# First gathering pass of a graph network: two buffers of edge sums and two banks of typed products in place of one and four

### What is the reference?

```python
x = x + _L0_gnn_ref(h, edge_index, ...)      # GCN: sum over edges of (h @ W), scaled, plus b
h = jnp.maximum(_layernorm(x, axis=-1), 0.0)
x = x + _L1_gnn_ref(h, ...)                  # in it, for each of 4 edge types r:
    m = m + mask * (xj @ W[r])               # typed products
    out = jax.ops.segment_sum(m * edge_weight[:, None], dst, ...)
```

### What was edited?

`agg` becomes two tensors used by turns, the typed products use two banks by turns instead of four, and TensorE's wait ahead of the sums of group g asks for the vector additions of group g-2 and before, where it asked for those of group g-1. PSUM stays full.

```diff
-        agg = [ps("agg", [P, GN], F32)] * 2
+        agg = [ps(f"agg{p}", [P, GN], F32) for p in range(2)]
         pT = [ps(f"pT{k}", [P, GH], F32) for k in range(H)]
...
-        y = Typed(sc, w.typed[0], ([0, 1, 2, 3], [0] * J))
+        y = Typed(sc, w.typed[0], ([0, 1], [0] * J))
...
                 def ahead(g, par, gi):
-                    pe.wait_ge(s_x, g + 2)
+                    pe.wait_ge(s_x, g + 1)
                     e.sums(pe, rc, g, par, gi, fresh=True)
```

### Where does the old version spend its time?

The page is one execution under the profiler, slowest core; times in us unless marked ns, Lnnn a source line. Parts: engine busy times, 40 slices in busy tenths (PEclk is TensorE's granted clock), DMA queues, the critical chain, the costliest instruction groups (busy, mean ns, idle before and its releaser), DMA issues. The chain is left out here.

```text
span 6436.1 us, 107275 instructions
## 1 busy us (share of the span) xinstructions
PE 5224.9 (81%) x25435; PEld 3704.6 (58%) x25435; DVE 4180.8 (65%) x15185; ACT 2915.4 (45%) x6519; POOL 4528.9 (70%) x4402
## 2 busy tenths in 40 slices
PE   6888888356799989997787999899967767776776
PEld 4555555245566645545555888566656656665665
DVE  8999999467566544446666999699833434434454
ACT  5666666268577722224443222377723323331000
POOL 4888888733677577757776777577667767776776
PEclk9999999778899999998888999999977877877787
DMA  1000000066699978877885666699844444445665
GB/s 42 3 3 3 3 3 3 3 219 247 238 363 364 354 267 309 309 284 258 283 281 205 225 229 230 224 331 329 316 133 143 145 125 143 144 144 156 188 188 163
DMA packets 355634, 1222.99 MB, mean 190 GB/s; under 512 B 102862, under 2 KB 110432, under 8 KB 329908
## 3 DMA queue, kind: packets, MB, share of 16 engines
q1 hardware_dynamic: 216724, 982.46, 42.1%
q0 software_dynamic: 138784, 239.18, 15.1%
HBM read 597.10 MB, written 623.29 MB: 190 GB/s over the span
## 5 line engine op out<-in xcount | busy, mean ns | idle before, releaser
L732 POOL DMA_INDIRECT gath<-table_a,slots_fwd x1323 | 1280.8, 968 | 489.0 <-issue 364.5
L732 POOL DMA_INDIRECT gath<-typed,slots_fwd x882 | 854.0, 968 | 375.0 <-issue 234.7
L732 POOL DMA_INDIRECT gath<-table_b,slots_fwd x882 | 846.4, 960 | 323.6 <-issue 253.3
L283 POOL DMA_INDIRECT meta_fwd<-pay_fwd,idx x400 | 490.8, 1227 | 184.5 <-issue 183.6
L283 POOL DMA_INDIRECT meta_rev<-pay_rev,idx x400 | 490.4, 1226 | 121.9 <-issue 121.9
L732 POOL DMA_INDIRECT gath<-table_b,slots_rev x441 | 441.2, 1000 | 165.5 <-issue 134.1
L457 ACT ACTIVATE hotw<-hotc,part_fwd 125x128 bf16<-125x128 bf16 x1200 | 393.9, 391 | 342.5 <-DVE hotc L368 341.0
L827 PE MATMUL gcn_agg<-gcn_onehot,gath 128*128 128x128 f32 x1568 | 309.5, 320 | 244.4 <-DMA gath<-table_a,slots_fwd 122.9
L478 PE MATMUL p_weights<-hot,hotw 125*128 125x392 bf16 x2400 | 467.5, 331 | 17.7 <-ACT hotw L457 2.0
L1811 ACT ACTIVATE gcn_h<-gcn_hb,dinv 128x128 f32<-128x128 f32 x784 | 239.7, 388 | 457.6 <-DVE gcn_hb L1787 451.0
L827 PEld LDWEIGHTS gcn_agg<-gcn_onehot,gath 128*128 128x128 f32 x1568 | 237.7, 206 | 356.7 <-issue 338.0
(11 more groups left out here) (317 smaller groups left out, 12716.3 us busy)
## 6 DMA issues: line engine op xcount, KB each, us to landing
typed<-gcn_first_tab SPq DMA_DIRECT2D x49, 2048.0 KB
typed<-rgcn_first_tab SPq DMA_DIRECT2D x49, 2048.0 KB
gate_sums<-gate_out_u SPq DMA_DIRECT2D x49, 1024.0 KB
gated_u<-gate_sums SPq DMA_DIRECT2D x49, 1024.0 KB, 7.2
table_a<-dense_a SPq DMA_DIRECT2D x49, 512.0 KB, 2.6
x_state<-dense_x SPq DMA_DIRECT2D x49, 512.0 KB, 3.6
gcn_first_xt<-x_state SPq DMA_DIRECT2D x49, 512.0 KB
x_state<-gcn_first_xo SPq DMA_DIRECT2D x49, 512.0 KB
```

Of the source, the lines that this page charges most:

```text
L283: pool.indirect_dma_start(m.meta[s][:, :], bass.IndirectOffsetOnAxis(ap=idx[:, at:at + 1], axis=0), pay[s][:, c * UN + u, :], None).then_i ...
L732: pool.indirect_dma_start(self.m.gath[par][k][:, :], None, self.table, bass.IndirectOffsetOnAxis(ap=at, axis=0)).then_inc(self.s_gath[par] ...
```

### What were the times without the change?

| what | value |
|---|---|
| time, median of 3 | 6441.49 us (6438.59 to 6445.54) |
| profiled execution, its own time | 6437.86 us |
| its span | 6436.1 us |
| first and last matmul of typed products in the pass | 1687.3 us and 2254.0 us |
| a copy of a product (ScalarE) | 568 / 586 / 591 ns, least, median, most |
| PE busy over the whole span | 81% |
| ScalarE busy over the whole span | 45% |

### What was expected?

PE (466.32 of 480 us busy) and DMA (share 0.98) were taken as nearly full together; a loop through copy 5 adds 0.8 to 1.16 us over 48 repeats, 40 to 56 us, taken as 50: 6491 us, range 6468 to 6516.

### What happened to the run time?

Slower: a run takes 0.59% more time than it did.

The changed kernel took 6480.05 us (median of 8 runs, 6476.2 to 6483.15), the kernel before 6440.95 us beside it (median of 8, 6437.46 to 6451.25): a ratio of 1.0059, 95% interval 1.0048 to 1.007, so 39 us slower.

What follows compares the result with a forecast made beforehand.

Steps and rivals of the forecast that it cites:

- The second buffer of sums removes a wait that ends nothing: TensorE's wait ahead of the sums: no row shows it waiting for the vector addition, so a second buffer moves nothing earlier.
- Product 7 ends 1.16 us later, a period near 12.5 us: Second half of a step: product 7 waits for copy 5, ends at 2014.65 us, and delays sums and next statistics.
- two banks just keep pace in the first half of a step: First half of a step: two banks of typed products suffice, so no loss was reckoned there.
- The sum, 50 us from a span of 40 to 56: Whole pass: 0.8 to 1.16 us lost per repeat over 48 repeats, with 50 us taken, giving 6491 us.
- what DMA gives back: Transfers in the pass: DMA drops below its limit and returns some of its waits; no separate size given.
- The lower end: Loss over the pass against the average step of 11.66 us: 0.8 us a step, 40 us over 48 repeats.
- The upper end: Loss over the pass against the sampled step of 11.3 us: 1.16 us a step, 56 us over 48 repeats.
- Some of its waits: The forecast's words for the part of its waits that DMA returns once below its limit; no size given.
- The rival, DMA holds the pass and hides the bank wait: Pass held by DMA at 0.98 share, bank wait hidden in slack: about 6435 us; chance of faster 0.04.

### Why was the prediction right, and where one term was too large?

The forecast was 6491 us in a range of 6468 to 6516, slower with a chance of 0.86. The kernel took 6480.05 us, 39 us more than before.

**The main cause, shown.** A group has eight typed products, 0 to 7, and copy j is ScalarE's copy of product j out of its bank. With two banks, product 6 can't start before copy 4 has emptied its bank, nor product 7 before copy 5, and ScalarE comes late to both: copy 4 stands behind the root of the next group's statistics and a copy of the transposes, copy 5 behind copy 4 and two ReLUs. TensorE works in order, so the next sums wait too, and the next statistics need those sums. That closes a loop of about 12.5 us. Two banks with nothing else changed took 6481.6 us, the full loss. The same two banks with the root moved behind copy 4 and the ReLUs behind copy 5 took 6446.2 us beside 6444.5 us for the kernel before: no loss that the runs can show (ratio 1.0001, 0.9992 to 1.0011). Three banks, where product 7 needs only copy 4 and product 6 copy 3, took 6445.2 us, also none. How much of the loss is the root's place and how much the ReLUs' stays open, as both were moved at once.

Two things that the Trainium skill states on its page "PSUM — Partial Sum Buffer" bear on this. By its section "Summary: rules for kernel authors" a bank is guarded by a semaphore when another engine reads it; the changed kernel does so, and its trace has the load of weights of product 7 at 2010.19 us, 0.05 us after the end of copy 5 at 2010.14. By its section "Engine vs sequencer instructions" matmuls start and complete in program order and ScalarE's queue is first in, first out; the trace agrees, with the sums at 2011.16 us behind product 7, and copy 5 at 2009.57 us behind the two ReLUs that started at 2008.79.

**"The second buffer of sums removes a wait that ends nothing": right.** The kernel with two banks and one buffer (6481.6 us) and the one with two banks and two buffers (6480.05 us) agree within their spread, and TensorE's waits for the copies are 208.2 and 208.3 us. VectorE's addition still follows the sums of its own group, and it is over long before the next sums: in the changed kernel one ends at 2005.13 us, and the next sums start at 2011.16. The wait did end something in one place that the forecast's rows left out, ahead of the first typed product: with one buffer TensorE waited there for the additions, 4.8 us and 1.7 us (matmuls at 1666.12 and 1675.68 us of the kernel before). With two buffers those waits are gone, and waits for gathered rows have grown from 23.7 to 32.4 us in their place; the first product starts 1.7 us earlier, less than the spread of the runs.

**"Product 7 ends 1.16 us later, a period near 12.5 us": right.** From product 4 to the next sums the sampled step took 4.70 us against 3.44, 1.26 us more. The mean step, from the load of weights of the first group's product 0 to that of the last group's, was (2285.65 - 1685.63)/48 = 12.50 us, against 11.66 us before. Where DMA interferes least, with the store of the residual left out of both kernels, the steps are (2229.37 - 1684.75)/48 = 11.35 and (2284.54 - 1686.32)/48 = 12.46 us, 1.12 us apart, against the 1.16 reckoned. That two banks just keep pace in the first half of a step held as well: its four products took 3.68 us, against 3.60 before.

**The sum, 50 us from a span of 40 to 56: the upper part was wrong.** The mis-sized term is what DMA gives back. The lower end compared the new step of 12.5 us with the average step of the pass before, 11.66 us, and gave 40 us; that is what came, 39. The upper end compared it with one sampled step of 11.3 us that no transfer held up. But the pass before did not run like that throughout. Its vector additions waited 33.0 us in 32 places for a store to leave their buffer, with a DMA share of 0.98; in the changed kernel that wait is absent, at 0.94. Leaving out the store of the residual shows the size: the four-bank kernel gained 15 us and the two-bank kernel nothing, and the loss grew from 39 to 54 us. The giveback is thus about 15 us (13.5 by the lengths of the passes). "Some of its waits" was the right thought, but 50 us took only 6 of it off the 56. Whether lighter traffic as a whole or the one store fewer ahead of the same semaphore freed those 15 us was not told apart.

**The rival, DMA holds the pass and hides the bank wait: wrong as a whole, right in part.** With an eighth of the traffic gone (0.5 of about 4.1 MB a group) the four-bank pass got 15 us shorter out of 566, not an eighth. TensorE's own work was the floor: it was busy 437.56 of 440 us there. DMA waits hid 15 us of the 54 that the banks cost.

**The shape of the loss.** A view in which each bank is worth a share would put three banks halfway. It does not hold: four and three banks took the same time (ratio 0.9996, 0.9986 to 1.0005), two cost 0.6%. What matters here is which copies the last products of the step need, and when the other engine gets to them.

### What carries over to other kernels?

In this kernel a ring of PSUM banks between two engines had to cover the stretch in which the reader does something else; look in the reader's order for that stretch before you count banks. When banks are wanted for another purpose, first try to move the reader's copies ahead of work that is needed later: here the same two banks cost 39 us or nothing that shows, by the place of two copies. Size a new step against the average step of before, and treat waits for transfers in the old one as time that a slower step gets back.

### What was not expected of the hardware?

With three banks the load of weights for product 7 waited 0.54 us for copy 4 in a step where no wait was expected, and still no time was lost. The load runs ahead of the matmuls, and those did not stop: the four products took 3.60 us, as in the kernel before. So the waits of the loads say little about the loss, and the stops of the matmuls say more. The loads waited for copies 183.2 us in the changed kernel and 141.3 us in the one with its copies moved ahead, where the loss was gone; the matmuls waited 25.1 us in 44 places and 6.7 us in 10.
